# A two-layer graph attention kernel: layer 0's scores kept as rows of j, one common maximum, sums placed among layer 1's units

**Profile.** How to read it: one execution, slowest core, us unless ns; L and a number is a source line. 1 busy time by engine, 2 the same in 40 slices (tenths; PEclk the granted TensorE clock), 3 DMA queues, 4 the chain that set the end, 5 groups by cost and what they waited for, 6 DMA issues and landing times. The chain is left out here.

```text
span 2402.7 us, 31074 instructions
## 1 busy us (share of the span) xinstructions
PE 2190.3 (91%) x10845; PEld 1350.4 (56%) x10845; DVE 1757.3 (73%) x3217; ACT 993.9 (41%) x1393; POOL 461.2 (19%) x290
## 2 busy tenths in 40 slices
PE   3889999899999999999999999989999899999784
PEld 3774655657465574645657465565746556564431
DVE  2457777878777787877777777787877778787675
ACT  2553533535343362524435353453535336353210
POOL 1110121313112130311313122131311213030001
PEclk9999999999999999999999999999999999999887
DMA  2211010020111002010210201002020100200000
GB/s 66 71 36 53 27 62 27 27 77 30 63 35 62 27 28 71 27 62 28 65 41 27 70 28 62 27 30 76 28 70 28 62 27 27 70 31 32 1 18 18
DMA packets 54111, 103.05 MB, mean 43 GB/s; under 512 B 4799, under 2 KB 37570, under 8 KB 53954
## 3 DMA queue, kind: packets, MB, share of 16 engines
q1 hardware_dynamic: 53888, 100.94, 12.6%
q10 hardware_dynamic: 66, 0.01, 0.0%
HBM read 84.17 MB, written 16.78 MB: 42 GB/s over the span
## 5 line engine op out<-in xcount | busy, mean ns | idle before, releaser
L795 PE MATMUL f_n_ps<-f_qs,f_hb 128*65 128x512 f32 x2048 | 936.4, 610 | 16.4 <-DVE f_qs L1113 15.4
L1113 DVE SCALAR_TENSOR_TENSOR f_qs<-f_ub,f_V,f_mT 128x1024 f32<-128x1024 f32 x512 | 646.6, 1322 | 36.9 <-ACT f_ub L942 27.9
L795 PEld LDWEIGHTS f_n_ps<-f_qs,f_hb 128*65 128x65 f32 x2048 | 280.6, 141 | 581.1 <-issue 510.2
L1042 DVE TENSOR_TENSOR f_pT_lo<-f_t_ps,f_pT_hi 128x1024 fp32r<-128x1024 f32 x128 | 156.1, 1220 | 285.3 <-ACT f_pT_hi L900 285.3
L947 ACT ACTIVATE f_nT<-f_n_ps 65x1024 f32<-65x1024 f32 x64 | 65.4, 1021 | 624.4 <-PE f_n_ps L795 624.4
L1295 POOL TENSOR_TENSOR f_rstd<-f_var,half 128x8 f32<-128x8 f32 x32 | 82.3, 2571 | 1066.9 <-DVE f_var L1016 1066.9
L707 PE MATMUL f_e_ps<-f_hT_hi,f_ahT_hi 128*128 128x512 f32 x512 | 244.7, 478 | 5.3 <-DVE f_ahT_lo L1037 3.1
L912 ACT ACTIVATE f_ps<-f_ps,f_nm 128x1024 f32<-128x1024 f32 x128 | 147.4, 1152 | 202.9 <-DVE f_nm L1053 202.7
L1305 POOL TENSOR_SCALAR f_off<-f_adj 128x1024 bf16<-128x1024 uint32 x128 | 189.0, 1477 | 196.8 <-PE f_e_ps L711 138.5
L1053 DVE CUSTOM_DVE_ANT_0 f_ps<-f_e_ps,f_pos 128x1024 f32<-128x1024 f32 x128 | 156.0, 1219 | 94.9 <-issue 54.4
L707 PE MATMUL f_e_ps<-f_hT_lo,f_ahT_hi 128*128 128x512 f32 x512 | 207.6, 406 | 0.0
(11 more groups left out here) (131 smaller groups left out, 2824.7 us busy)
## 6 DMA issues: line engine op xcount, KB each, us to landing
f_adj<-in_adj SPq DMA_DIRECT2D x128, 512.0 KB, 3.3
f_xs<-in_x SPq DMA_DIRECT2D x16, 1024.0 KB, 6.5
out<-f_y SPq DMA_DIRECT2D x16, 1024.0 KB, 8.8
wa<-in_L_gnn_W SPq DMA_DIRECT2D x4, 64.0 KB, 2.2
aT<-in_L_gnn_a SPq DMA_DIRECT2D x4, 1.0 KB, 2.2
attn_rows<-in_L_gnn_a_src ACTq DMA_DIRECT2D x1, 5.0 KB
attn_rows<-in_L_gnn_a_dst ACTq DMA_DIRECT2D x1, 5.0 KB
rows<-in_L_gnn_bias ACTq DMA_DIRECT2D x1, 1.0 KB
```

Of the source, the lines that this page charges most:

```text
L795: last = pe.matmul(n_ps[0:E + 1, half_, :], hb[:, j, h, :], qs[u % Q_RING][:, half_ * 512:(half_ + 1) * 512], start=(j == 0), stop=(j == R ...
L1042: dve.tensor_tensor(pT[1][:].rearrange("p j i -> p (j i)"), flat(t_ps[:]), pT[0][:].rearrange("p j i -> p (j i)"), ALU.subtract).then_inc( ...
L1113: dve.scalar_tensor_tensor(qs[u % Q_RING][:], ub[h], V[:, j, h:h + 1], mT[p][:, j, :], ALU.max, ALU.mult)\
```

**Timings so far.**

| what | value |
|---|---|
| profiled execution, its own time | 2404.53 us |
| its span | 2402.7 us |
| mean granted TensorE clock | 0.965 of full speed |
| TensorE busy over the span | 2190.3 us (91%) |
| VectorE busy | 1757.3 us (73%) |
| ScalarE busy | 993.9 us (41%) |
| GpSimd busy | 461.2 us (19%) |
| from 280 to 2240 us (steady): TensorE, VectorE, ScalarE, GpSimd | 1859.2, 1508.0, 849.4, 412.7 us of 1960 |
| weighing a unit on VectorE, mean | 1.32 us |
| low part of a tile's transposed weights on VectorE, mean | 1.22 us |
| GpSimd's small operation after a wait, mean | 0.7 us |
| stretch 1200 to 1482 us | two passes, 64 units weighed |

**Computes.**

```python
# layer 0, h = relu(layernorm(x)), one graph
e = leaky_relu((h * a_0) @ h.T, 0.2)              # 1024 x 1024, symmetric
alpha = softmax(where(adj == 1, e, -9e15), axis=-1)
x = x + alpha @ h
# layer 1, h = relu(layernorm(x)), four heads of 64
hw = h @ W[head]
w = leaky_relu(hw @ a_src[:, None] + hw @ a_dst[None, :], 0.01)
att = softmax(where(adj == 0, -1e9, w), axis=-1)
out = relu(att @ hw + bias) + hw                  # then a layer norm per head
x = x + out
```

**Patch.** Since the scores are symmetric, a tile of 128 rows is read as 128 rows of j against all i: the exponentials are then already the stationary operand that the sum over j needs. All eight score tiles of a graph are made first and kept in `T`. One common extreme for the whole graph stands in for the extreme of each row: VectorE takes it over the free axis, TensorE transposes it, VectorE reduces it again and TensorE spreads it. A column of ones beside h (`hs` grows by two columns) gives the row sums. ScalarE takes each exponential twice, once rounded and once in full. The mask enters the scores transposed, by a product whose stationary operand is the strip and whose moving operand is the identity; GpSimd makes layer 1's bytes from `T`. The adjacency is loaded as strips of 128 columns into one buffer. `e_ps` becomes two buffers; the high and low parts of h share memory with the transposed h, and those of the weights with its scaled transpose. The closing norm's last step goes from VectorE to ScalarE.

```diff
+            def load_adj(g, j, where, signal):
+                sp.dma_start(where, adj[g, :, j * P:(j + 1) * P].rearrange("(k p) j -> p k j", p=P)).then_inc(signal, 16)
             def one_pass(g, p, do0, do1, do2, more):   # sync
-                for r in range(R):
-                    n = g * R + r
-                    if do0:
-                        need(sp, S["off_ready"], n - ADJ_RING + 1)
-                        sp.dma_start(adj_t[r % ADJ_RING][:], adj[g, r * P:(r + 1) * P, :]).then_inc(S[f"adj{r % ADJ_RING}_in"], 16)
-                    if r == 6 and more:
+                for j in range(R):
+                    if j == 1 and more:
                         load_x(g + 1, 1 - p)
-                    if r == 6 and do2:
+                    if j == 5 and do2:
                         need(sp, S["out_ready"], g - 1)
                         sp.dma_start(out[g - 2, :, :].rearrange("(r p) d -> p r d", p=P), y[:]).then_inc(S["out_stored"], 16)
+                    if more:
+                        need(sp, S["off_ready"], (g + 1) * R + j)
+                        load_adj(g + 1, j, adj_t[:], S["adj_in"])
...
             def scores(g, r, do2):
...
-                    last = pe.matmul(e_ps[:, half_, :], identb[:], off[r % ADJ_RING][:, cols], start=False, stop=True)
+                    for kk in range(4):
+                        last = pe.matmul(e[:, half_, kk * P:(kk + 1) * P], off[:, half_ * 4 + kk, r * P:(r + 1) * P], identb[:],
+                                         start=False, stop=(kk == 3))
...
             def one_pass(g, p, do0, do1, do2, more):   # tensor
+                if do1:
+                    turn_h1(g - 1, 1)
                 for r in range(R):
                     if do0:
+                        scores(g, r, do2)
+                    if do2 and r == 0:
+                        turn_head(g - 2, H - 1, tiles)
                     if do1:
+                        if r == 0:
+                            project(g - 1)
+                        if r == 1:
+                            turn_ends(g - 1)
                         if r == 2:
+                            spread_tops(g - 1)
+                        if r == 4:
+                            turn_u(g - 1)
+                        if r == 5:
+                            spread_u(g - 1, 0)
+                            spread_u(g - 1, 1)
+                        if r == 6:
+                            spread_u(g - 1, 2)
+                            spread_u(g - 1, 3)
+                for u in range(UNITS):
+                    if do0 and u == 2:
+                        turn_low(g)
+                    if do0 and u == 3:
+                        spread_low(g)
+                    if do0 and u in SUM_AT:          # 6, 8, ... 20
+                        sum0(g, SUM_AT.index(u), do1)
+                    if do1 and u in HEAD_AT:         # 9, 17, 26
+                        turn_head(g - 1, HEAD_AT.index(u), tiles)
+                    if more and u == TURN_AT:        # 24
+                        turn_h(g + 1, 0)
+                        turn_h(g + 1, 1)
+                    if do0 and u == TURN1_AT:        # 31
+                        turn_h1(g, 0)
+                    if do1:
+                        unit(g - 1, u)
...
+            def exponents(g, i):
+                m = g * R + i
+                if i == 0:
+                    need(act, S["bias_ready"], g + 1)
+                    need(act, S["mt_ready"], (g + 1) * R)
+                    need(act, S["e_ready"], (g + 1) * R)
+                if i >= 2:
+                    need(act, S["o_ready"], m - 1)
+                t = T[:, :, i * P:(i + 1) * P]
+                act.activation(pT[i % 2][0], t, ACT.Exp, bias=bias, scale=-1.0).then_inc(S["pT_ready"], 1)
+                act.activation(t, t, ACT.Exp, bias=bias, scale=-1.0).then_inc(S["p_ready"], 1)
...
+            def leaky(g, r):
+                stand(S["pos_ready"], g * R + r + 1)
+                dve.tensor_tensor_reduce(T[:, r, :], flat(e_ps[r % 2][:]), T[:, r, :], -SLOPE0, 3.0e38, ALU.add, ALU.min,
+                                         nm[:, r:r + 1]).then_inc(S["t_ready"], 1)
+            def lowest(g):
+                stand(S["t_ready"], (g + 1) * R)
+                dve.tensor_reduce(low, nm[:], AX_X, ALU.min).then_inc(S["low_ready"], 1)
+                dve.tensor_copy(hs[0][:, :, D:DO], one[:].unsqueeze(2).broadcast_to([P, R, 2])).then_inc(S["one_ready"], 1)
+            def lowest_of_all(g):
+                need(dve, S["low_psum"], g + 1)
+                dve.tensor_reduce(low1, low_turned, AX_X, ALU.min).then_inc(S["low1_ready"], 1)
+            def set_bias(g):
+                need(dve, S["lows_psum"], g + 1)
+                dve.tensor_scalar(bias, low_all, SHIFT, None, ALU.add).then_inc(S["bias_ready"], 1)
+                dve.tensor_reduce(worst[:, bass.ds(g, 1)], low_all, AX_X, ALU.max, apply_absolute_value=True)\
+                    .then_inc(S["worst_ready"], 1)
+            def rest_of_p(g, i):
+                need(dve, S["p_ready"], g * R + i + 1)
+                dve.tensor_tensor(pT[i % 2][1], T[:, :, i * P:(i + 1) * P], pT[i % 2][0], ALU.subtract).then_inc(S["pT_lo_ready"], 1)
...
             def one_pass(g, p, do0, do1, do2, more):   # vector, its second half
+                units(0, 2)
+                if do0:
+                    leaky(g, 7)
+                    lowest(g)
+                units(2, 3)
+                if do0:
+                    lowest_of_all(g)
+                units(3, 4)
+                if do0:
+                    set_bias(g)
+                    rest_of_h(g)
+                if do2:
+                    tail_gamma(g - 2)
+                units(4, 5)
+                if do2:
+                    tail_add(g - 2)
+                units(5, 7)
+                if do0:
+                    rest_of_p(g, 0)
+                units(7, 8)
+                for i in range(R):
+                    u = 8 + 2 * i
+                    units(u, u + 1)
+                    if do0 and i + 1 < R:
+                        rest_of_p(g, i + 1)
+                    if do1 and i == 0:
+                        residual(g - 1, 1 - p)
+                    if do1 and i == 4:
+                        head(g - 1, 0)
+                    if do1 and i == 7:
+                        head(g - 1, 1)
+                    units(u + 1, u + 2)
+                    if do0:
+                        add0(g, p, i)
+                    if more and i == 3:
                         stats_of_x(g + 1, 1 - p)
+                    if more and i == 4:
                         shifted(g + 1, mv0, rstd0, shift0, S["rstd0_ready"], S["sh0_ready"])
                 if do0:
+                    aggregate(mv1, stats1, S["st1_ready"], S["ln1_step"], (g + 1) * R)
+                    with_eps(g, mv1, S["st1_ready"], var1, S["var1_ready"])
+                    farthest(g)
+                units(24, 27)
+                if more:
+                    scale_hT(g + 1, 0, 0)
+                if do0:
+                    shifted(g, mv1, rstd1, shift1, S["rstd1_ready"], S["sh1_ready"])
+                units(27, 28)
...
+            def missing(g, j, source, signal, value):  # gpsimd
+                need(pool, S["e_ready"], (g - 1) * R + j + 1)
+                stand(signal, value)
+                pool.tensor_scalar(off[:, :, j * P:(j + 1) * P], source, BIG, -BIG, ALU.mult, ALU.add).then_inc(S["off_ready"], 1)
+            def edges(g, p, j):
+                if j == 0:
+                    need(pool, S["q_ready"], (g - 1) * UNITS)
+                stand(S["t_ready"], g * R + j + 1)
+                pool.tensor_scalar(mT[p][:, j, :], T[:, j, :], EDGE, None, ALU.is_lt).then_inc(S["mt_ready"], 1)
             def one_pass(g, p, do0, do1, do2, more):
+                for j in range(R):
+                    if do0:
+                        edges(g, p, j)
+                    if do2 and j == 0:
+                        inverse_root(g - 2, hvar, S["hve_ready"], hrstd, S["hrstd_ready"], R * H)
+                for j in range(R):
+                    if more and j == 5:
                         root0(g + 1)
+                    if more:
+                        missing(g + 1, j, adj_t[:].bitcast(U32), S["adj_in"], (g * R + j + 1) * 16)
+                if do0:
+                    inverse_root(g, var1, S["var1_ready"], rstd1, S["rstd1_ready"], R)
```

More of the change, by code:

```diff
@@ L34 @@
 Q_RING = 4
-ADJ_RING = 2
+SHIFT = 70.0
+FAR = 2.0 ** 70
+EDGE = 2.0 ** 60
+DO = D + 2
 TINY = 2.0 ** -100
@@ L41 @@
 PRODUCTS = ((0, 0), (1, 0), (0, 1))
-UNIT_PLAN = [(0, 0)] * 4 + [(0, 8), (4, 4), (4, 4), (4, 0)]
-END_PLAN = (2, 2)
+SUM_PRODUCTS = ((0, 0), (0, 1), (1, 0))
+SUM_AT = [6 + 2 * i for i in range(R)]
+HEAD_AT = [9, 17, 26]
+TURN_AT = 24
+TURN1_AT = 31
 class Steps:
@@ L614, in plain_path @@
[L614 removed]
+        e_ps = [pb(f"e{i}_ps", [P, 2, 512]) for i in range(2)]
+        om_ps = pb("om_ps", [P, 2, 512])
         n_ps = pb("n_ps", [P, 2, 512])
```

(215 more changed lines are left out.)

423 lines of the change are left out of this document (145 added, 278 removed).

**Outcome.** Change in run time: +0.97%.

The changed kernel takes 2431.09 us, the median of four runs (2426.47 to 2435.77), beside 2407.89 us before (four runs as well). The ratio is 1.0097 with a 95% interval of 1.0069 to 1.0124: slower by about one per cent.

The account below looks back on a forecast made before the run. TensorE, busy about 134 of 141 us a pass, was taken to bound the kernel. 141 - 13.4 + 7 + 10 = 145 us a pass, less some 15 us in the first, gave 2450 us, range 2290 to 2540.

Parts of the forecast that it names:

- The work taken away: On TensorE: transposes of the weights (135.2 us) and mask (79.5 us) go, 214.7 us over 16 graphs, 13.4 a pass.
- The seam: Before the sums: VectorE has over 20 us of work, TensorE's units 11 us; about 14 us idle, 7 more.
- The strip chain: Next graph's mask through one buffer: 70 us against about 58 us of units and sums; some 10 us reach TensorE.
- The ends: In the first pass: some 15 us come off the total.
- The sum: Over one pass: 141 - 13.4 + 7 + 10 = 145 us.
- The way named to the other side: Strips land fast enough or VectorE's queue of four units hides the chain: 135 us a pass, kernel 2310 us; faster 0.38.

**Why the prediction was right, and which of its terms were wrong.**

**The outcome and its main cause.** The forecast was 2450 us and slower, and the kernel took 2431 us, 1.0097 of the time before. The main cause: the change takes TensorE work off the path that is worth about 100 us, and two new waits of TensorE take more than that back: its idle time grows from 7.4 to 17.9 us a pass. Undoing both things that make them (the store issued first, the closing norm back on VectorE), and leaving the rest of the change in, brings 2431 down to 2308 us, 99 us below the kernel before. One wait is at layer 1's first head, whose result VectorE writes over y: the store of the graph two behind stood in the transfer list behind the load of x and five strips of the mask, VectorE stood up to 4.4 us until y had left, and TensorE 2.8 to 7.2 us. Issuing the store first is worth 58.5 us alone. The other is at the seam, where a pass turns from the scores to the units: the closing norm on ScalarE delays the last score tiles and then VectorE's work on y, and TensorE stands 8.8 us there. The norm back on VectorE is worth 74.0 us alone. Neither wait is gone with both edits: 4.9 us remain at the seam and 2.2 us at the sum in most passes.

**The work taken away: right in kind, mis-sized.** The forecast took the busy time of the two groups of transposes, 214.7 us or 13.4 us a pass, as what they cost. Doing those transposes twice in the kernel before added 101.0 us, 6.3 us a graph. A group's busy time covers each burst from its first start to its last end and so includes the tail of the pipe, in which the next burst already runs (in the trace of before one burst of eight starts at 1200.95 us and has 1.04 us, and the next matmul starts at 1201.75); and a part of what remains falls into idle time. The second copy added 170.6 us to its groups, 146.4 us to TensorE's busy time and 101.0 us to the kernel's. The mask's transposes show the tail: the second 1024 of them add 58.0 us where the first 1024 have 79.5, which is 57 ns each, while the row's mean for one is 221 ns.

The Trainium skill (Trainium Kernel Development and Optimization, Performance Expectations) says that the busy time of matmuls is a bad metric for how close a kernel is to its roofline, because matmuls are pipelined. The same reason shows here in a price: doing 214.7 us of group time twice cost 101.0 us. The Trainium skill (TensorE: Matmul & The Clock Gate, Wait — 56ns, not 53.3ns?) gives 55.6 ns from start to start at 128 columns and the full clock; the 57 ns per added transpose of the mask agree.

**The seam: the right place, mis-sized.** The forecast was that VectorE, with over 20 us of work ahead of the first sum against 11 us of units on TensorE, would leave TensorE idle for some 14 us there, 7 more than a pass idled. The two figures differ by some 9, so the 14 does not follow from them; the trace has 8.8 us a pass, all ended by VectorE. What the forecast didn't see is ScalarE's share: it put the whole of it on VectorE's list, and with the norm off ScalarE the seam falls to 5.2 us, although VectorE has 4.6 us more to do.

**The strip chain: the right chain, the wrong end of it.** The forecast had the strips, one buffer and behind the load of x, run for 70 us against 58 us of units and hold up layer 1's root behind the last strip, at 10 us a pass. The strips were quicker (3.8 us to land where 5.5 was estimated, 1.3 us to convert, about 6 us from one to the next instead of 8), and GpSimd waited 9.4 us for VectorE's variance ahead of that root, so nothing waited for the last strip. But the store stood in the middle of the same list, and it was the store that came late. The forecast counted the store as 4 to 5 us of queue time and did not ask who waits for it. Issued first, with the strips still in one buffer, the kernel gained 58.5 us, 4 us a pass and not 10.

**The ends.** The forecast took off 15 us in the first pass. Layer 1's first residual, which marks its end, starts only 3.5 us earlier; the passes at the other end, with layer 1 alone and with the closing norm alone, gave 12.5 and 3.9 us. The sum, 20 us, was near; the place was not.

**The sum.** The terms were 13.4 saved against 17 of new idle time. Measured from 280 to 2180 us, TensorE is busy 94.8% of a pass of 142.3 us before and 87.7% of one of 145.3 us after: 134.9 and 127.4 us busy, 7.4 and 17.9 us idle. Both terms were too large by about 6, so their difference, 4 us forecast and 3.0 us measured a pass, was close by luck. The 127.4 us also hold matmuls at a lower clock: behind a wait of 6.06 us for a sum, at a granted clock of 0.50, the sum took 2.3 us longer than one at the full clock, so a wait can cost more than its length and hide a part of the work saved. The way named to the other side, a pass of 135 us with no chain in it, is near what the kernel takes with both edits (138.0 us, 2308 us in all where 2310 was named), though what had to go was the store's place and the norm, and not the strips.

**What to carry to other kernels.**

A buffer that is rewritten each pass can have its store on the path: look where that store stands in the issuing engine's list, what the list waits for ahead of it, and which engine's next write waits for the store. Price work that is to be removed from a pipelined engine by doing it twice in the kernel that has it, and take the result as near the lower end; the busy time of the groups was about twice the price here. Work moved to an engine with a low busy share still has a place in that engine's list: ScalarE was busy for 42% of the span and yet its norm, put between the last score tiles, held two other engines.

**What the runs showed of the hardware that was not expected.**

After TensorE's 6 us wait for the sum, the granted clock is at the lower of its two levels for the stretch behind it (1.2 instead of 2.4 GHz). The stretches of the wait and behind it in the changed kernel (length, TensorE, weight loads, VectorE, ScalarE, GpSimd, granted clock, DMA):

```profile
1383.70:1389.70 6.00, 0.03 (x1) 0.00 (x0) 4.27 (x14) 1.02 (x1) 3.71 (x4) 0.91 0.42 133
1389.70:1394.00 4.30, 4.22 (x20) 4.25 (x21) 3.99 (x5) 0.00 (x0) 0.24 (x1) 0.50 0.43 125
```

A sum at the full clock and this one, each with the unit behind it:

```profile
1213.48 1.20 PE L754 MATMUL f_om_ps<-f_hT_hs_hi,f_ahT_pT_lo 128*128 128x258 f32 x8 [1.34 <-DVE f_xs L1097]
...
1216.43 1.88 PE L812 MATMUL f_n_ps<-f_qs,f_hb 128*65 128x512 f32 x4
...
1389.78 2.06 PE L754 MATMUL f_om_ps<-f_hT_hs_hi,f_ahT_pT_lo 128*128 128x258 f32 x8 [6.06 <-DVE f_xs L1097]
...
1395.07 2.06 PE L812 MATMUL f_n_ps<-f_qs,f_hb 128*65 128x512 f32 x4
```

From the start of the sum to that of the unit are 2.95 us at the full clock and 5.29 us here, so this wait costs 2.3 us beyond its own length. Behind the seam's wait the granted clock is at the lower level as well:

```profile
1344.40:1346.90 2.50, 2.49 (x3) 0.76 (x4) 2.50 (x2) 0.00 (x0) 0.00 (x0) 0.50 0.00 0
```

```profile
1347.80 0.19 PEld L812 LDWEIGHTS f_n_ps<-f_qs,f_hb 128*65 128x65 f32 x2 [1.40 <-DVE f_qs L1153]
```

There it cost little, since the next unit's weights came from VectorE only at 1347.80 us, when TensorE was about done with the slow one. Shorter waits went either way. With the store first, 2.93 us of waiting were followed by 1.89 us for the sum's first eight matmuls, which take 1.20 us at the full clock. With the store first and the norm back on VectorE, waits of 2.2 us were followed by 1.20 us in some passes and by up to 2.06 us in others.

A small operation can cost more on another engine than the page's busy share lets one expect. The bytes of layer 1's mask took 1.10 us a tile on ScalarE before and take 3.02 us on GpSimd; 32 activations of 128 x 64 take 11.0 us a pass on ScalarE (0.44 us each, and they overlap) where two full-width operations take 4.6 us on VectorE. A load of 512 KB in rows of 512 bytes landed in 3.8 us (the median), 0.5 us later than the same bytes in rows of 4 KB.
